# The term matrices of the first stage spread between gated pairs, and another order of its first loads and products

## The edit

The four pairs that feed the terms (matrices 0 to 7 before) now stand as pairs 0, 4, 8 and 12 among the 43. The seven terms of each are made beside the six matrices that follow the pair, two beside the first of them and one beside each of the others. `au` and `dl` have one buffer each in place of two, the raw weights four in place of six for the gated matrices, and terms and gated blocks each have their own A21 tile. Blocks are stored in the new order, and the host orders the down weights alike. At the start seven loads of x stand without a wait in buffers of their own (the eighth takes the fifth's place), two of the raw loads wait for later loads of x, the early products stand ahead of the turns of x, the weight sums of matrix 0 ahead of the last sums of x, and S2x is made before S3x. The first loads of down weights have other waits.

```diff
@@ -80,17 +80,19 @@
     A12x = at("A12x", 81920, 8192, BF16)
     S2x = at("S2x", 98304, 8192, BF16)
     XOP = {1: A11x, 2: A12x, 6: S2x, 5: S1x, 7: S3x, 3: S4x, 4: A22x}
-    raw = [at("raw%d" % i, 114688 + 8192 * i, 4096, BF16) for i in range(5)]
-    Tm = at("Tm", 155648, 6144, BF16)
-    raw.append(at("raw5", 167936, 4096, BF16))
-    dl = [at("dl0", 147456, 2048), at("dl1", 167936, 2048)]
+    au = at("au", 114688, 2048)
+    dl = at("dl", 122880, 2048)
+    raw = [at("raw%d" % i, 131072 + 8192 * i, 4096, BF16) for i in range(4)]
+    Tm = at("Tm", 163840, 6144, BF16)
     blk = [at("blk%d" % i, 176128 + 7168 * i, 3584, BF16) for i in range(2)]
-    A21b = at("A21b", 190464, 512, BF16)
-    au = [at("au0", 191488, 2048), at("au1", 199680, 2048)]
+    A21g = at("A21g", 190464, 512, BF16)
     Gt = at("Gt", 191488, 2048)
-    Ut = [at("Ut0", 207872, 512), at("Ut1", 209920, 512), at("Ut2", 199680, 512)]
-    xr0 = [at("xr0_%d" % i, 147456 + 16384 * i, 4096) for i in range(3)]
+    Ut = [at("Ut%d" % i, 199680 + 2048 * i, 512) for i in range(3)]
+    A21t = at("A21t", 205824, 512, BF16)
+    xr0 = [at("xr0_%d" % i, o, 4096) for i, o in enumerate(
+        (0, 16384, 32768, 98304, 114688, 163840, 180224))]
+    xr0.append(xr0[4])
     xn0 = [at("xn0_%d" % i, 196608 + 4096 * i, 2048, BF16) for i in range(2)]
     A21x = at("A21x", 204800, 2048, BF16)
...
@@ -211,22 +214,30 @@
     cops += [(n, i) for n in range(2, NMAT) for i in (1, 2, 3)]
     CN = {ni: i + 1 for i, ni in enumerate(cops)}
+    TERM_PAIRS = (0, 4, 8, 12)
+    is_term = lambda n: n // 2 in TERM_PAIRS
+    gated_pairs = [q for q in range(NPAIR) if q not in TERM_PAIRS]
+    fp = {q: i for i, q in enumerate(gated_pairs)}
+    plan = {n: [] for n in range(NMAT)}
+    for j in range(4):
+        plan[8 * j + 2] += [(j, 0), (j, 1)]
+        for m in range(2, 7):
+            plan[8 * j + 1 + m].append((j, m))
+    SEQ = []
+    for n in range(NMAT):
+        SEQ += [("t", j, m) for j, m in plan[n]]
+        if n % 2 and not is_term(n):
+            SEQ.append(("g", fp[n // 2], 0))
+    BN = {key: i for i, key in enumerate(SEQ)}
     def slot(n, part):
-        return (2 * n + part) % 4 if n < 8 else (2 * (n - 8) + part) % 6
-    RN, used, PREV = {}, [0] * 6, {}
-    last_in = [None] * 6
-    for n in range(NMAT):
-        for part in range(2):
-            s = slot(n, part)
-            used[s] += 1
-            RN[n, part] = 16 * used[s]
-            PREV[n, part] = last_in[s]
-            last_in[s] = (n, part)
+        return (2 * n + part) % 4
     ev = [(0, 1), (1, 1)] + [(0, i) for i in (2, 3, 4)] + [(1, i) for i in (2, 3, 4)]
-    ev += [(n, i) for n in range(2, NMAT) for i in ((1, 2, 3, 4) if n < 8 else (1, 2, 3))]
+    ev += [(n, i) for n in range(2, NMAT) for i in ((1, 2, 3, 4) if is_term(n) else (1, 2, 3))]
     EN = {ni: i + 1 for i, ni in enumerate(ev)}
...
@@ -292,11 +303,10 @@
     def sync(e):
         for tt in range(8):
-            if tt >= 3:
-                e.wait_ge(a0n, 2 * (tt - 3) + 2)
-                e.wait_ge(v0, 5 * (tt - 3) + 1)
-            e.dma_start(xr0[tt % 3][:, :], x_in[tt * 128:(tt + 1) * 128, :]).then_inc(
-                x_ld[tt % 3], 16)
+            if tt == 7:
+                e.wait_ge(a0n, 10)
+                e.wait_ge(v0, 21)
+            e.dma_start(xr0[tt][:, :], x_in[tt * 128:(tt + 1) * 128, :]).then_inc(x0_ld[tt], 16)
...
@@ -405,38 +411,35 @@
     def gpsimd(e):
-        for n in range(NMAT):
-            for part in range(2):
-                s = slot(n, part)
-                if n < 2:
-                    e.wait_ge(x_ld[(2, 0, 1, 2)[2 * n + part]], (16, 32, 32, 32)[2 * n + part])
-                prev = PREV[n, part]
-                if prev is not None:
-                    m, was = prev
-                    e.wait_ge(p2, PN[m, 2] if was == 0 else PN[m, 3])
-                    if was == 0:
-                        e.wait_ge(vT, 4 * m + 4)
-                if n >= 8 and s in (4, 5) and prev is None:
-                    e.wait_ge(vC, 32 * (3 if s == 4 else 4))
-                if n < 8:
-                    src = (w_up_p, w_gate_p)[n % 2][n // 2 + 4 * part]
-                else:
-                    src = (w_fg_p, w_fu_p)[n % 2][(n - 8) // 2 + FP * part]
-                e.dma_start(raw[s][:, :], src).then_inc(r_ld[s], 16)
+        order = [(0, 0), (1, 0), (0, 1), (1, 1)]
+        order += [(n, part) for n in range(2, NMAT) for part in range(2)]
+        for n, part in order:
+            s, q = slot(n, part), n // 2
+            if n < 2:
+                e.wait_ge(x0_ld[(2, 5, 3, 6)[2 * n + part]], 16)
+            elif part == 0:
+                e.wait_ge(p2, PN[n - 2, 2])
...
+                e.wait_ge(p2, PN[n - 2, 3])
+            if is_term(n):
+                src = (w_up_p, w_gate_p)[n % 2][n // 8 + 4 * part]
+            else:
+                src = (w_fg_p, w_fu_p)[n % 2][fp[q] + FP * part]
+            e.dma_start(raw[s][:, :], src).then_inc(r_ld[s], 16)
         for idx in range(U0[NG]):
             g = group_of_unit[idx]
             u = idx - U0[g]
             k = K0[(g // 2) % NP] + u
-            if idx < 10:
-                m = NMAT - 3 + idx // 4
-                if idx % 4 < 2:
-                    e.wait_ge(p2, PN[m, 2])
-                    e.wait_ge(vT, 4 * m + 4)
-                else:
-                    e.wait_ge(p2, PN[m, 3])
-            elif idx < 14:
-                e.wait_ge(p2, PN[NMAT - 1, 4])
-            else:
+            if idx == 0:
+                e.wait_ge(vC, 128)
+                e.wait_ge(aT, 112)
+            elif idx in (4, 8):
+                e.wait_ge(p2, PN[NMAT - 2 + (idx - 4) // 4, 2])
+                e.wait_ge(vT, 4 * (NMAT - 2 + (idx - 4) // 4) + 4)
+            elif idx in (6, 10):
+                e.wait_ge(p2, PN[NMAT - 2 + (idx - 4) // 4, 3])
...
@@ -489,15 +492,15 @@
             out = Pb[4 * (n % 2) + BANK[k]]
             m = n - 2
             if k == 1:
-                e.wait_ge(r_ld[slot(n, 0)], RN[n, 0])
+                e.wait_ge(r_ld[slot(n, 0)], 16 * (n // 2 + 1))
                 if n < 2:
                     e.wait_ge(a0e, 12)
-                elif m < 8:
+                elif is_term(m):
                     e.wait_ge(vE, EN[m, 4])
                 elif m % 2 == 0:
-                    e.wait_ge(aS, 4 * ((m - 8) // 2) + 4)
+                    e.wait_ge(aS, 4 * fp[m // 2] + 4)
                 else:
-                    e.wait_ge(vH, 4 * ((m - 8) // 2) + 4)
+                    e.wait_ge(vH, 4 * fp[m // 2] + 4)
             elif k == 2:
...
             elif k == 7:
                 e.wait_ge(aC, CN[n, 2])
+                if n == 0:
+                    e.wait_ge(vx, 15)
             elif k == 3:
+                if n == 0:
+                    e.wait_ge(vx, 16)
                 e.wait_ge(aC, CN[n, 3])
-                e.wait_ge(r_ld[slot(n, 1)], RN[n, 1])
+                e.wait_ge(r_ld[slot(n, 1)], 16 * (n // 2 + 1))
             elif k == 4:
...
@@ -535,8 +542,8 @@
         for tt in range(4):
             turn0(tt)
         for tt in range(4, 8):
+            product(*prods[tt - 4])
             turn0(tt)
-            product(*prods[tt - 4])
         for n, k in prods[4:]:
             product(n, k)
...
+                e.activation(dst, halves(au[:, t * 512:(t + 1) * 512]), AF.Copy).then_inc(aT, 1)
         for n, i in cops[:6]:
             copy(n, i)
-        for n in range(2, 10):
-            j = (n - 2) // 2
-            silus = n == 8
+        for n in range(2, NMAT):
+            gate = n % 2 == 0 and not is_term(n)
             copy(n, 1)
-            if n % 2 == 0:
-                terms(j, 0)
-                terms(j, 1)
-            if silus:
+            if gate:
                 silu(e, n, 1)
-            copy(n, 2)
-            if n < 9:
-                copy(n, 3)
-            terms(j, 2 if n % 2 == 0 else 5)
-            if silus:
-                silu(e, n, 2)
-            if n % 2 == 0:
-                terms(j, 3)
-                terms(j, 4)
-            else:
-                terms(j, 6)
-            if n == 9:
-                copy(n, 3)
-            if silus:
-                silu(e, n, 3)
-                silu(e, n, 4)
-        for n in range(10, NMAT):
-            copy(n, 1)
-            if n % 2 == 0:
-                silu(e, n, 1)
+            for j, m in plan[n]:
+                if m == 0:
+                    terms(j, m)
             copy(n, 2)
             copy(n, 3)
-            if n % 2 == 0:
+            for j, m in plan[n]:
+                if m:
+                    terms(j, m)
+            if gate:
...
-            TT(part(S3x), part(A11x), a21, ALU.subtract).then_inc(vx, 1)
             e.wait_ge(vx, 4 * r + 1)
             TT(part(S2x), part(S1x), part(A11x), ALU.subtract).then_inc(vx, 1)
-            e.wait_ge(vx, 4 * r + 3)
+            TT(part(S3x), part(A11x), a21, ALU.subtract).then_inc(vx, 1)
+            e.wait_ge(vx, 4 * r + 2)
```

(249 more changed lines are left out.)

4 lines of the change are left out of this document (removed).

## What the kernel has to compute

```python
def ref(x, ...):                                   # x: (1, 8192, 4096)
    h = layernorm(x)
    up, delta = h @ up_w.T, h @ gate_w.T - local_point          # 1024 columns each
    out = up @ local_approx_output.T
    for m in 1..6:
        tmp = delta**m / m! * up                                # as exp(m log|delta| - ..) and sign
        if m > 4: tmp = tmp * (abs(delta) <= 2.5)
        out = out + tmp @ fuse_weight[:, :, m-1].T
    out = out + (silu(h @ ffn_gate_w.T) * (h @ ffn_up_w.T)) @ ffn_down_w.T   # 9984 columns
    x = x + layernorm(out)
    h = layernorm(x)
    ...   # h @ W_base.T + b_base, and a rank-16 part of 8 experts, top 2 by a router
    return x + layernorm(...)
```

## Baseline

| | before |
|---|---|
| time, median of 3 | 4637.12 us (4636.62 to 4644.67) |
| time of the profiled execution | 4639.18 us |
| span of the profiled core (slowest of 8) | 4637.4 us |
| PE busy | 4282.7 us, 92% |
| DVE busy | 2257.7 us, 49% |
| ACT busy | 483.0 us, 10% |
| span of the other cores | 4610.4 to 4636.4 us |
| granted clock, mean of each core | 0.961 to 0.966 |

### Its profile

One profiled execution on the slowest core, in us unless ns is written; L12 is line 12 of the kernel. 1 busy time (PEld: TensorE's weight loads), 2 busy tenths in 40 slices (PEclk: granted clock), 3 DMA queues, 4 the chain that ended last, 5 costly groups with the idle time before them and its releaser, 6 DMA issues.

```text
span 4637.4 us, 56058 instructions; the slowest of 8 cores (4610.4 to 4637.4 us)
## 1 busy us (share of the span) xinstructions
PE 4282.7 (92%) x20024; PEld 1962.8 (42%) x20024; DVE 2257.7 (49%) x3164; ACT 483.0 (10%) x684; POOL 268.0 (6%) x510
## 2 busy tenths in 40 slices
PE   4878999999999999999999999979999998289975
PEld 2333444444444444444444444434444443244432
DVE  6575333333333333333566666666666667532123
ACT  5222111111111111111000000000000000410002
POOL 0000000000000000000000000000000000000000
PEclk9989999999999999999999999989999999689987
DMA  6666555555555555555667767776676674965568
GB/s 184 143 154 159 114 101 112 103 103 113 101 111 104 104 112 101 109 105 105 167 160 172 155 166 170 166 199 142 160 175 151 166 171 136 250 166 118 117 194 292
DMA packets 143401, 676.27 MB, mean 146 GB/s; under 512 B 16288, under 2 KB 16288, under 8 KB 113696
## 3 DMA queue, kind: packets, MB, share of 16 engines
q0 software_dynamic: 72864, 356.61, 43.7%
q1 hardware_dynamic: 70272, 316.09, 19.1%
HBM read 913.22 MB, written 116.00 MB: 222 GB/s over the span
## 4 chain that ended last, share of the span: by engine, by line
PE 84%; DMA 8%; DVE 5%; issue 2%; ACT 1%; SPq 0%; DVEq 0%; POOL 0%; ACTq 0%; POOLq 0%
PE P L528 42%; PE P L587 34%; PE P L621 7%; DMA c0r<-sc_c 2%; DMA sc_blk<-blk 1%; DMA Fr<-bb_bc 1%; DMA xr<-x_in 1%; DMA W<-w_b_p 1%; DVE X1r L1189 1%; DMA hs<-sc_blk 1%; DMA out<-X1r 1%; DVE st L838 0%; DVE bnall L1076 0%; DVE xr L1279 0%; DVE bn L1130 0%
## 5 line engine op out<-in xcount | busy, mean ns | idle before, releaser
L587 PE MATMUL P<-ru,hs 128*128 128x512 bf16 x4288 | 974.0, 381 | 23.9 <-DMA hs<-sc_blk 20.6
L1104 DVE TENSOR_TENSOR C<-P,C 128x512 f32<-128x512 f32 x1056 | 711.0, 688 | 530.2 <-PE P L587 529.3
L587 PE MATMUL P<-Tu,hs 128*128 128x512 bf16 x3216 | 740.0, 381 | 20.8 <-DVE C L1104 20.8
L587 PEld LDWEIGHTS P<-ru,hs 128*128 128x128 bf16 x4288 | 421.5, 98 | 538.2 <-issue 38.3
L587 PEld LDWEIGHTS P<-Tu,hs 128*128 128x128 bf16 x3216 | 315.9, 98 | 405.9 <-issue 31.2
L621 PE MATMUL P<-W,X 128*128 128x512 bf16 x1792 | 403.5, 383 | 25.9 <-DMA W<-w_b_p 25.9
L528 PE MATMUL P<-S2x,Tm 128*128 128x512 bf16 x1376 | 323.4, 390 | 47.8 <-ACT dl L714 32.1
L928 DVE TENSOR_TENSOR Ut<-P,Ut 128x512 f32<-128x512 f32 x117 | 80.6, 689 | 557.2 <-PE P L528 555.7
L528 PE MATMUL P<-S3x,Tm 128*128 128x512 bf16 x1376 | 316.4, 384 | 13.6 <-ACT Gt L714 7.5
L928 DVE TENSOR_TENSOR Gt<-P,Gt 128x512 f32<-128x512 f32 x117 | 80.6, 689 | 498.5 <-PE P L528 498.5
L528 PE MATMUL P<-S4x,raw 128*128 128x512 bf16 x1376 | 311.0, 379 | 3.6 <-ACT Ut L714 3.6
(11 more groups left out here) (137 smaller groups left out, 2599.7 us busy)
## 6 DMA issues: line engine op xcount, KB each, us to landing
ru<-w_dn_p POOLq DMA_DIRECT2D x268, 512.0 KB, 13.7
hs<-sc_blk SPq DMA_DIRECT2D x268, 448.0 KB, 9.2
raw<-w_fg_p POOLq DMA_DIRECT2D x78, 1024.0 KB, 10.0
raw<-w_fu_p POOLq DMA_DIRECT2D x78, 1024.0 KB, 9.9
sc_blk<-blk SPq DMA_DIRECT2D x67, 896.0 KB, 4.8
xr<-x_in SPq DMA_DIRECT2D x16, 2048.0 KB, 20.0
W<-w_b_p POOLq DMA_DIRECT2D x64, 512.0 KB, 17.6
sc_x<-xr SPq DMA_DIRECT2D x8, 2048.0 KB, 18.7
```

The costliest lines, as they stand in the source:

```text
L587: inst = e.matmul(Pb[banks[BANK[k]][j]][:, :], hs[hidx % 18][:, o:o + 128], w, start=(u == 0 and k in FIRST), stop=(u == np_ - 1), skip_gr ...
L1104: TT(dst, src, dst, ALU.add).then_inc(v3, 1)
```

## Timing with the edit

Run time went down by 1.6%.

The kernel became faster: the ratio to the kernel before is 0.9837, with a 95% interval of 0.9808 to 0.9865. On 4637 us this is 76 us (63 to 89), and two runs after took 4561.2 and 4566.4 us. The two other runs after and one of the runs before had a die (four of the cores) at a lower granted clock and took about 180 to 720 us more; such runs are left out here, and such runs or dies in the experiments.

A forecast was written before the change was run, and what follows sets the result against it. The prediction took TensorE to bound the kernel, never idle outside a few stretches. Its terms summed as 4637 - 75 + 4 - 5 - 3 - 2 = 4556 us, range 4540 to 4582.

The forecast's parts named there:

- 75 us are lost in the term groups (70 from 180 to 420 us, 5 from 420 to 540), by waits and the granted clock: First stage, 180 to 540 us: TensorE loses 75 us against the undisturbed gated rate, and nearly all should come back.
- the terms fit beside 24 gated matrices, 4 us stay for small waits: Mixed matrices of the first stage: VectorE needs about 13.5 of 24.2 us each, fitting between evictions; 4 us of waits remain.
- the start gives 5 us by three sums of weights and S2x made earlier, and 3 us by a product ahead of each turn of x and by loads that wait less: Before the long row of products: reordered sums give about 5 us; earlier products and x loads may give 3 us more.
- the end of the stage may give 2 us: End of the first stage: a possible gain of 2 us.
- The rival: In 24 mixed matrices, terms hold back evictions 10 us each, adding 240 us, about 4792 us; chance of slower 0.03.

## Afterwards

### Why the prediction was right

The forecast was 4556 us with a range of 4540 to 4582; measured were 4561 and 4566 us. The main cause of the outcome is that the terms no longer come in dense groups. Before, seven terms had to be made beside every two matrices, up to about 430 us. Each needs one of two block buffers, whose last block has to be stored to HBM first: ScalarE of core 3 waited 81 us for such stores between 160 and 430 us. Copies of PSUM banks stood behind the terms in ScalarE's program, and TensorE waited for the copies. The number that shows the cause: the kernel after was run with the seven terms of a pair again beside two matrices, and with the old order of copies, evictions and sums in these two. The row of products that fills the first stage then took 2123 us in place of 2064, against 2134 before (mean of the four cores whose clock was not low from the start). So 59 of 70 us came back. What gave the other 11 us stays open, and no run tells the density of the terms from the order in the programs, or from the stores of the blocks.

- The step "75 us are lost in the term groups (70 from 180 to 420 us, 5 from 420 to 540), by waits and the granted clock": right. On core 3, from which it was read, the row got 76.2 us shorter, but this is the core that gained most: the eight cores gained 63 to 76 us, 69.3 on the mean. The granted clock was 0.86 to 0.91 there and is 1.00 now.
- The step "the terms fit beside 24 gated matrices, 4 us stay for small waits": right in its outcome. Between the second product of the row and its last one core 3 has no wait at all, at 42 to 58% of VectorE's time. But the room was reckoned in VectorE's time, and that had not run out before: VectorE was busy 67 to 74% from 180 to 420 us, while ScalarE waited for the stores of blocks. The forecast doesn't name this wait. It went with the groups: after the change no core has it between 100 and 900 us.
- The step "the start gives 5 us by three sums of weights and S2x made earlier, and 3 us by a product ahead of each turn of x and by loads that wait less": right in kind, the second term too small. The row started 10.8 us earlier on the mean (12.9 on core 3). With the sums of weights and the products in the old order it started 4.2 us later, with the loads alone put back 6.1 us later: the loads gave twice the 3 us. Before, each x load from the fourth on waited for the tile three before it.
- The step "the end of the stage may give 2 us": wrong. The down stage's first half blocks come later than TensorE wants them: from the last product of the first stage to the first product with summed weights 19.4 us pass on the mean of eight cores in place of 14.8 (25.6 in place of 15.7 on core 3). With four weight loads held back for one more product this went back to 14.8 us, but a part of the waits turned up at later half blocks (3.3 us up to 2320 us, in place of 4.6), and the run did not get shorter. From the last product to the end of the run 2387.5 us passed on the mean against 2384.7; in three other kernels with the same loads it was 2385.1 to 2390.3, so these 2.7 us are hardly more than the scatter.
- The rival, that terms beside 24 matrices would hold evictions as before and cost 240 us, did not come true. Its mechanism is real, as the kernel with dense terms shows by waits of up to 12.0 us on copies behind terms, but one term beside a matrix doesn't set it off.

By means the row gave 69.3 us where the forecast had 71 (75 less 4), the start 10.8 where it had 8, and the end took 2.7 where it had a gain of 2; together the mean span fell by 77.3 us, against 81 forecast. So a part of the nearness is luck, as the misses at the start and the end offset each other. The time of the slowest core fell by 72.7 us in the two profiled executions, a little less, because it is another core: core 3 fell by 82.5 us, core 4, now the slowest, by 70.0.

### What to carry to other kernels

Side work that fits on average can still stall the main engine where it comes in lumps: here one piece beside each step was hidden and seven beside two were not. Look for what the lump runs out of. Here no engine was full; the pieces waited for two buffers to be stored, and a copy that the main engine needed stood behind them in the program. Price such a stall by the rate of matmuls in the stretch against that of one without stalls, since the clock takes a share beside the waits, and look at more cores than one: they differed by 14 us in what the stalls cost. A load that starts earlier can displace one that is needed sooner, and holding it back may only move the wait to the next one.

### What the runs showed of the hardware

A wait cost TensorE more than its length. Between 180 and 420 us of core 3 before, TensorE was idle 56 us, but its 788 matmuls at the full rate of 215.7 ns would have left 70 us free; the granted clock was 0.86 to 0.91, partly at the 1.2 GHz level. One such wait, with dense terms:

```profile
383.43 5.82 PE L534 MATMUL P<-S2x,Tm 128*128 128x512 bf16 x16 [11.00 <-ACT Ut L710]
389.08 3.62 PE L534 MATMUL P<-S1x,raw 128*128 128x512 bf16 x16
```

After 11.0 us without work the granted clock was 0.50, the 1.2 GHz level, from 383 to 387 us. The first product took 5.65 us from start to start in place of 3.45, and the next one ran at full rate. At the start of the row, behind waits of 5.3 and 5.4 us, it was alike: the row began 12.9 us earlier on core 3, but its first product took 6.28 us in place of 4.94, so by its second product 11.6 us were left of the gain.

The granted clock can also be low while TensorE never waits. With dense terms, cores 0 and 1 ran their products from the start of the row at 4.20 us each in place of 3.45, and core 0 had a granted clock of 0.81 from 130 to 170 us with TensorE busy all the time. Cores 2 to 5 of the same execution did not. Cores 6 and 7, where it lasted to 424 and 428 us, had rows of 2171 and 2173 us against 2123 us on cores 2 to 5, so clocks have to be compared before rows are. Why these cores and not the others isn't shown.
